# A vision tower with a selective scan: one run of 128 scan steps per core, with the decays kept in SBUF

**Trace summary.** How to read it: one execution, slowest core, us unless ns; L and a number is a source line. 1 busy time by engine, 2 the same in 40 slices (tenths; PEclk the granted TensorE clock), 3 DMA queues, 4 the chain that set the end, 5 groups by cost and what they waited for, 6 DMA issues and landing times.

```text
span 7172.2 us, 231916 instructions
## 1 busy us (share of the span) xinstructions
PE 5775.5 (81%) x93472; PEld 4524.1 (63%) x93472; DVE 5365.3 (75%) x3976; ACT 3081.5 (43%) x4248; POOL 4346.0 (61%) x1033
## 2 busy tenths in 40 slices
PE   6588848984988678888976988488848985888889
PEld 5477637772777467766755776377727773677667
DVE  3699859994999589972237998599859995999622
ACT  2344434443444444443423444344434443444433
POOL 0688638881888188840006885488728881888300
PEclk9789978887988878988987889688978987889889
DMA  5877477775777477740058774777657774777300
GB/s 141 215 242 242 161 167 242 242 226 103 244 244 241 91 239 241 241 142 2 4 137 223 240 245 142 185 244 241 206 121 243 242 243 78 249 245 241 125 2 5
DMA packets 547011, 1313.95 MB, mean 183 GB/s; under 512 B 188345, under 2 KB 266370, under 8 KB 535170
## 3 DMA queue, kind: packets, MB, share of 16 engines
q1 hardware_dynamic: 546834, 1311.52, 60.3%
HBM read 1247.78 MB, written 63.34 MB: 183 GB/s over the span
## 4 chain that ended last, share of the span: by engine, by line
PE 52%; DVE 11%; issue 11%; SPq 9%; DMA 7%; POOL 5%; ACT 4%; DVEq 0%; ACTq 0%; POOLq 0%
PE ps L544 22%; PE ps L529 10%; DVE big L1046 10%; DMA ring<-dtx_home 5%; POOL ring L1195 5%; SPq L332 4%; PE ps L694 4%; PE ps L685 3%; ACT ps L811 3%; PE ps L459 2%; SPq L325 2%; SPq L353 2%; PE ps L558 2%; PE ps L476 2%; DMA dt_home<-ring 1%
## 5 line engine op out<-in xcount | busy, mean ns | idle before, releaser
L1195 POOL TENSOR_TENSOR ring<-ring,bcrow 128x2080 f32<-128x2080 f32 x1024 | 4331.1, 4250 | 2361.5 <-DMA ring<-dtx_home 2355.0
L1046 DVE TENSOR_TENSOR_SCAN big<-ps,ring 128x780 f32<-128x780 f32 (+2 forms) x2688 | 4644.8, 1789 | 698.2 <-POOL ring L1195 507.9
L811 ACT ACTIVATE ps<-ps 128x780 f32<-128x780 f32 (+2 forms) x2688 | 2168.2, 816 | 3044.7 <-PE ps L529 3044.6
L544 PE MATMUL ps<-big,cw 128*32 128x64 f32 x66560 | 2836.9, 304 | 10.2 <-DVE big L1046 10.0
L529 PE MATMUL ps<-dtr,aw 19*128 19x130 bf16 (+2 forms) x19072 | 1617.5, 224 | 1181.9 <-DVE big L1046 646.2
L544 PEld LDWEIGHTS ps<-big,cw 128*32 128x32 f32 x66560 | 2256.3, 131 | 242.7 <-issue 72.2
L529 PEld LDWEIGHTS ps<-dtr,aw 19*128 19x128 bf16 x19072 | 1136.3, 100 | 1743.8 <-DVE big L1046 899.9
L1164 DVE SCALAR_TENSOR_TENSOR ring<-ps,ring 104x128 f32<-104x128 f32 x320 | 90.2, 344 | 363.2 <-PE ps L694 363.2
L895 ACT ACTIVATE z<-ps,vffn 128x416 f32<-128x416 f32 x320 | 193.9, 607 | 271.5 <-PE ps L685 250.2
L694 PEld LDWEIGHTS ps<-big,z 128*104 128x104 f32 x2560 | 287.2, 170 | 21.7 <-issue 20.3
L694 PE MATMUL ps<-big,z 128*104 128x128 f32 x2560 | 291.7, 273 | 0.0
(11 more groups left out here) (155 smaller groups left out, 2374.5 us busy)
## 6 DMA issues: line engine op xcount, KB each, us to landing
ring<-dtx_home SPq DMA_DIRECT2D x4096, 260.0 KB, 3.8
dtr<-dt_home SPq DMA_DIRECT2D x1536, 48.8 KB
big<-in_x SPq DMA_DIRECT2D x48, 784.0 KB, 8.2
xc_home<-big SPq DMA_DIRECT2D x8, 2080.0 KB, 9.6
dtx_home<-big SPq DMA_DIRECT2D x32, 520.0 KB, 11.4
dt_home<-big SPq DMA_DIRECT2D x64, 260.0 KB, 11.5
xcg<-xc_home SPq DMA_DIRECT2D x128, 130.0 KB, 4.6
aw<-a_home SPq DMA_DIRECT2D x576, 8.0 KB
```

What stands on the lines that cost most here:

```text
L544: mm = nc.tensor.matmul(ps[32 * (st % 4):32 * (st % 4) + 32, 6, part_of * 128 + b * HD:part_of * 128 + (b + 1) * HD], cw[:, 32 * t + 24 - ...
L811: nc.scalar.activation(unit_ring(b, u), unit_ring(b, u), ACT.Exp).then_inc(a_ready, 1)
L1046: nc.vector.tensor_tensor_scan(states[b][:, unit_cols(b, u)], unit_ring(b, u), ring[:, unit_cols(b, u)], 0.0, ALU.mult, ALU.add)\
L1195: nc.gpsimd.tensor_tensor(slot, slot, b_row, ALU.mult).then_inc(b_ready, 1)
```

**Old kernel.**

| | before |
|---|---|
| time, median of 3 (lowest to highest) | 7209.83 us (7207.59 to 7227.13) |
| profiled execution: its own time / its span | 7173.98 us / 7172.2 us |
| VectorE busy; the scans' part of it | 5365.3 us (75%); 4644.8 us |
| TensorE matmul busy | 5775.5 us (81%) |
| GpSimd busy; the products with B | 4346.0 us (61%); 4331.1 us |
| ScalarE busy | 3081.5 us (43%) |
| DMA, mean over the span | 183 GB/s, 1313.95 MB |
| mean granted TensorE clock | 0.861 |

**Task.**

```python
xm, z = split(x @ in_w)                       # 128 -> 2 x 256
xc = silu(causal_conv(xm, cw, 4 taps) + cb)
B, C = split(xc @ xw)                         # 2 x 64 per token
dt = softplus(xc @ dw + db)                   # 256 per token
A = -exp(alog)                                # 256 x 64
# for every token, in order, from h = 0:
h = exp(dt[..., None] * A) * h + (dt * xc)[..., None] * B[:, None, :]   # 256 x 64 states
y = einsum('bdn,bn->bd', h, C) + D * xc
out = layer_norm((y * silu(z)) @ ow + x) * g + b
```

**Patch.** All 64 images of a layer are scanned in one run: 4 layers times 32 groups make 128 steps, in one software pipeline over the layers. Beside the scans of step s the same engines make the projections, convolution (as four shifted products on TensorE), silu, dt, B and C of group s + 3, and the output projection and norm of group s - 1; x, z, xc, B and C go through DRAM. Silu is made from exponentials and logarithms, so that one table serves ScalarE throughout. The weights of all layers are prepared beside the embedding. The decays are written to SBUF, 16 pairs in a slot, two slots; a scan takes 16 pairs (2080 columns) instead of 5 to 7. GpSimd also makes four small operations of 260 columns per step (`dt_sum`, `dt_times_x`, `rest`, `low`). Attention and experts stay in two halves, one after the other at the end.

```diff
-UNITS = [[7, 7, 6, 6, 6] * 2, [7, 7, 6, 6, 6, 6, 6, 5, 5, 5, 5]]
+STEPS = LAYERS * NG          # NG = 32
+LEAD = 3
+SC = SLOT * GT               # 16 * 130
+FILLS = [6, 6, 4]
+        decay = sb("decay", [128, 2 * SC])
...
+        def fill_tile(k, j):
+            t, n = (3 * k + j) % 2, FILLS[j] // 2 * GT
+            return ps[:, 2 * t:2 * t + 2, 0:n]
+        def decay_tile(k, j):
+            at, n = k % 2 * SC + sum(FILLS[:j]) * GT, FILLS[j] * GT
+            return decay[:, at:at + n].rearrange("p (b c) -> p b c", b=2)
+        def slot(ap, k):
+            return ap[:, k % 4 * SC:(k % 4 + 1) * SC]
...
 # ScalarE
-                        nc.scalar.activation(unit_ring(b, u), unit_ring(b, u), ACT.Exp).then_inc(a_ready, 1)
+            def decays(s, k, j):
+                if j == 0:
+                    act.wait_ge(scanned, s * 8 + (k + 7))
+                act.wait_ge(filled, s * NF + (3 * k + j + 1 + NF))
+                nc.scalar.activation(decay_tile(k, j), fill_tile(k, j), ACT.Exp).then_inc(a_ready, 1)
...
 # VectorE
-                        nc.vector.tensor_tensor_scan(states[b][:, unit_cols(b, u)], unit_ring(b, u),
-                                                     ring[:, unit_cols(b, u)], 0.0, ALU.mult, ALU.add)\
+            def scan(s, k):
+                if k % 4 == 0:
+                    dve.wait_ge(y_done, s * 2 + (k // 4 + 1))
+                dve.wait_ge(a_ready, s * NF + (3 * k + 5))
+                dve.wait_ge(b_ready, s * 8 + (k + 1))
+                nc.vector.tensor_tensor_scan(slot(states[k // 4], k), slot(decay, k % 2), slot(ring, k), 0.0,
+                                             ALU.mult, ALU.add).then_inc(scanned, 1)
...
 # GpSimd
-                            slot = ring[:, k * T:(k + 1) * T].rearrange("p (d t) -> p d t", t=GT)
-                            nc.gpsimd.tensor_tensor(slot, slot, b_row, ALU.mult).then_inc(b_ready, 1)
+            def drive(s, par, k):
+                if k == 0:
+                    pool.wait_ge(bc_ld, s * 16 + 16)
+                pool.wait_ge(dtx_ld[k % 4], s * 128 + (k // 4 * 64 + 64))
+                row = bcin[:, par, 0, 0:GT].unsqueeze(1).broadcast_to([128, SLOT, GT])
+                at = slot(ring, k).rearrange("p (d t) -> p d t", t=GT)
+                nc.gpsimd.tensor_tensor(at, at, row, ALU.mult).then_inc(b_ready, 1)
+            def dt_times_x(r, par):
+                pool.wait_ge(dt_ready, r + 1)
+                need(pool, dtx_st, r * 16)
+                nc.gpsimd.tensor_tensor(dtx[:], dt[:], pack[:, par, 2:4, 0:GT], ALU.mult).then_inc(dtx_ready, 1)
...
 # TensorE: new beside the scans, per step (a group of 130 tokens)
+            def in_x(r, par, h):
...
+                for shift in range(TAPS):
+                    now, then = images(px[:, h * GT:(h + 1) * GT])[:, :, shift:], images(xs)[:, :, 0:SEQ - shift]
+                    mm = nc.tensor.matmul(now, W["x"][:, h, TAPS - 1 - shift, :], then, start=(shift == 0),
+                                          stop=(shift == TAPS - 1), skip_group_check=True)
...
 # VectorE's order of work in a step
+            def run(s, par, L, g):
...
+                scan(s, 0)
+                scan(s, 1)
+                if tail_post:
+                    scale_out(s - 2)
+                scan(s, 2)
+                scan(s, 3)
+                if has_pre:
+                    conv_x(r, pr)
+                scan(s, 4)
+                scan(s, 5)
+                if has_post:
+                    gate_sums(s - 1)
+                if has_pre:
+                    silu_z(r, pr)
+                scan(s, 6)
+                scan(s, 7)
+            layer_steps(run, dve.Fori)
```

More of the change, by code:

```diff
@@ L62 @@
 GT = GI * SEQ
-NG = HB // GI
+GP = 132
+NG = B // GI
+NH = HB // GI
+STEPS = LAYERS * NG
+LEAD = 3
+X0 = 16 * (LEAD + 3)
 HD = 64
-UNITS = [[7, 7, 6, 6, 6] * 2, [7, 7, 6, 6, 6, 6, 6, 5, 5, 5, 5]]
-NU = sum(len(u) for u in UNITS)
 SLOT = 16
-SETS, ST = 10, 13
-TURNS_OF_SUMS = (SETS + 3) // 4 * ST
+SC = SLOT * GT
+FILLS = [6, 6, 4]
+NF = 8 * len(FILLS)
+SETS, ST = 12, 11
+RW = 2 * ST
+TURNS = SETS // 4 * ST
 KD = 19
-AHEAD = NU + 3
 NPAR = 2 * TAPS + 2 + 2 + 2 + 2 * NST
@@ L170, in bass_vit_tower @@
[L170 to L178, removed]
+        he_st, xe_st = sem("he_st"), sem("xe_st")
@@ L185, in bass_vit_tower, with need @@
         hid_mm, hid_done = sem("hid_mm"), sem("hid_done")
[L186 to L189, removed]
+        exp_mm, exp_added, acc_step = sem("exp_mm"), sem("exp_added"), sem("acc_step")
+        piece_done, out_st = sem("piece_done"), sem("out_st")
+        def need(eng, what, count):
+            if not isinstance(count, int) or count > 0:
+                eng.wait_ge(what, count)
@@ L230, in unit_ring, with flat @@
[L230 to L241, removed]
+        def flat(t):
+            return t[:].rearrange("p h t -> p (h t)")
@@ new lines, in decay_tile, with layer_steps @@
+        def decay_tile(k, j):
[3 more added lines that the diff above has]
+            return ap[:, k % 4 * SC:(k % 4 + 1) * SC]
+        def layer_steps(run, loop):
+            for L in range(LAYERS):
+                for g in range(3):
+                    run(NG * L + g, (NG * L + g) % 2, L, g)
+                with loop(0, 13) as i:
+                    for u in range(2):
+                        run(i * 2 + (NG * L + 3 + u), (3 + u) % 2, L, None)
+                for g in range(29, NG):
+                    run(NG * L + g, g % 2, L, g)
@@ L243, in bass_vit_tower, with stages, layer_of @@
+        def stages(s):
+            if not isinstance(s, int):
+                return True, True, True, True
+            return s >= 1, s >= 2, s + LEAD < STEPS, 1 <= s < STEPS - LEAD + 1
+        def layer_of(n, L, g, ahead):
+            return (n // NG) if g is not None else L
         class Group:
@@ L279, in _ @@
[L279 to L290, removed]
@@ new lines, in store_prep @@
+            def store_prep(L):
+                sp.wait_ge(prep_done, L + 1)
+                sp.dma_start(wp_home[L], wp).then_inc(wp_st, 16)
+                sp.wait_ge(a_step, 6 * L + 6)
+                for k in range(3):
+                    for i in range(3):
+                        row = (3 * k + i) * 2
+                        sp.dma_start(a_home[L, row:row + 2].rearrange("e d n -> d e n"),
+                                     awide[k][:].rearrange("p (e n) -> p e n", e=2)).then_inc(a_st, 16)
@@ new lines, in _, with load_x, store_dtx @@
+            for q in range(4):
+                load_a(0, q)
+            store_half(1)
+            sp.wait_ge(he_st, 16 * HALVES)
+            sp.wait_ge(xe_st, 16 * HALVES)
+            def load_x(r, par):
+                row = sp.snap(r)
+                need(sp, px_ld, r * 16)
+                need(sp, pack_st, r * 16)
+                need(sp, x_st, r * 16)
+                sp.dma_start(pack[:, par, 4, 0:GT], x_home[ds(row, 1)].rearrange("o d t -> (o d) t")).then_inc(px_ld, 16)
+            def store_dtx(r):
+                row = sp.snap(r)
+                sp.wait_ge(dtx_ready, r + 1)
+                sp.dma_start(dtx_home[ds(row, 1)].rearrange("o e d t -> d (o e) t"), dtx[:]).then_inc(dtx_st, 16)
@@ new lines, in store_x, with load_drive @@
+            def store_x(p):
+                row = sp.snap(p + NG)
+                sp.wait_ge(x_out, p + 1)
+                sp.dma_start(x_home[ds(row, 1)].rearrange("o d t -> (o d) t"), xo[:]).then_inc(x_st, 16)
+            def load_drive(s, k):
+                row = sp.snap(s)
+                sp.wait_ge(scanned, s * 8 + (k + 5))
+                for half in range(2):
+                    d, n = k * SLOT + half * SLOT // 2, SLOT // 2 * GT
+                    at = k % 4 * SC + half * n
+                    for e in range(2):
+                        sp.dma_start(ring[e:128:2, at:at + n],
+                                     dtx_home[ds(row, 1), e, d:d + SLOT // 2, :]
+                                     .rearrange("o d t -> o (d t)").broadcast_to([NST, n])).then_inc(dtx_ld[k % 4], 16)
@@ new lines, in load_dt, with load_bc @@
+            def load_dt(s, q):
+                row = sp.snap(s)
+                for k in range(3):
+                    sp.dma_start(dtr[32 * q + 6 * k:32 * q + 6 * k + 6, :],
+                                 dt_home[ds(row, 1), :, 32 * q:32 * q + 32, :]
+                                 .rearrange("o r d t -> (o r) (d t)")).then_inc(dtr_ld[q], 16)
+            def load_bc(s, par):
+                row = sp.snap(s)
+                sp.wait_ge(pack_st, s * 16 + 32)
+                sp.dma_start(bcin[:, par], zx_home[ds(row, 1), :, 5:7].rearrange("o d k t -> (o d) k t"))\
+                    .then_inc(bc_ld, 16)
@@ new lines, in load_zx @@
+            def load_zx(p):
+                row = sp.snap(p)
+                sp.dma_start(zxin[:], zx_home[ds(row, 1), :, 0:5].rearrange("o d k t -> (o d) k t")).then_inc(zx_ld, 16)
+            sp.wait_ge(zeroed, 5)
+            load_x(0, 0)
+            for r in range(LEAD):
```

(349 more changed lines are left out.)

1066 lines of the change are left out of this document (471 added, 595 removed).

**Forecast.** VectorE's scans and GpSimd's products were taken to shut each other out, 71.1 us a step; 128 steps make 9,100 us, plus about 280 and twice about 410 outside, giving 10,200 us, between 8,700 and 10,900.

**Outcome.** New time over old: 1.405, so slower.

The kernel after takes 10,138.7 us (median of 4, 10,135.83 to 10,140.19) against 7,211.6 us before: a ratio of 1.405 (95% interval 1.403 to 1.408). It is 2,927 us slower.

What follows compares the result with a forecast made beforehand.

Steps and rivals of the forecast that it cites:

- The step's sum: One step of the scan pipeline: VectorE's scans 35.0, GpSimd's products 34.0 and small operations 2.1 add to 71.1 us.
- What lies outside the steps: Before and after the scans: embedding and pipeline filling about 280 us, then twice attention and experts, about 410 us each.
- The expected gain: Between the scan stretches of the kernel before: the change takes 155 us off the path, eight times.
- VectorE's other operations and the new work of the other engines: Within a step: VectorE's other operations, some 2 us, fit beside GpSimd's products; TensorE and DMA nearly full.
- The other side: Scans and products do not exclude each other: about 39 us a step, kernel about 6,100 us; faster given 0.30.

**Why the prediction was right.**

**Main cause.** The change moved the decays from PSUM to SBUF, so that the scan reads two SBUF operands, and such a scan and a GpSimd operation that reads SBUF do not run at the same time: the one that starts second stands until the first is done. In the kernel after, the scan of 2080 columns takes 4.46 us at the shortest and 8.28 at the median, the product 4.21 and 8.42. In the kernel before, changing only that operand of the scan to SBUF took 11,016 us in place of 7,202. With the product cut to a sixteenth and the operands left in SBUF, the kernel after took 6,547 us with scans of 4.68 us; with the decays back in PSUM, scanned in three parts from two tiles, 8,198 us with products of 4.24 us. The Trainium skill (SBUF — State Buffer, Who interferes with whom) says that a VectorE instruction with two SBUF inputs contends with a GpSimd instruction that reads SBUF, and not with one that only writes it; these runs agree, the second half by a GpSimd fill of 1,950 columns, added to the kernel with the cut product: its 1.74 us (median) ran beside scans of 4.68 us without delay to either.

**The step's sum** was put at 35.0 us of scans, 34.0 of products and 2.1 of small operations, 71.1 in all; measured 69.9. The sum of the shortest lengths seen is 8 x 4.46 + 8 x 4.21 + 2.7 = 72.1, so about 2 us a step still overlap: the instruction that waits has its start behind it (a scan that waited ended 4.35 us after the product, where the shortest scan takes 4.46).

**What lies outside the steps** was put at 280 us ahead and 820 us behind; measured 307 and 887, 94 us more together. The 820 were two times 410, read from the end of the kernel before; but its last scan ended near 6,717 us of 7,172, not 6,740, so 455 us followed it there, output projection and norm included. The steps were put 156 us too high (9,100 against 8,944) and the rest 94 too low, and by luck the two errors partly cancel: the predicted 10,200 us are 0.6% above the measured 10,139.

**The expected gain did arrive.** Before, 7,172 us were 128 x 38.1 = 4,877 us of groups and 2,295 us of the rest; after, 8,944 us of steps and 1,193 us of the rest. The stages between the scans gave back about 1,100 us; the steps took about 4,070.

**VectorE's other operations and the new work of the other engines** were said to fit beside the products. They do: between 4,000 and 5,000 us GpSimd's products never waited for an operand, while VectorE still waited 131 us at its scans; ScalarE is busy 35% and TensorE 62% of the span.

**The other side** was a kernel without exclusion, at 39 us a step and 6,100 us. With the product cut to a sixteenth, a step took 41.9 us and the kernel 6,547 us, so the rest of the new pipeline runs not far above that estimate. What it would do with the full product and no exclusion is not shown: with the decays in PSUM the full product ran beside the scans, but a step took 54.7 us there, probably for want of more than two PSUM tiles, which no run tested.

**What to carry to other kernels.**

Where VectorE and GpSimd share the work, ask of every VectorE operation how many of its input tensors lie in SBUF. For the scans here, one input in PSUM let GpSimd's products run beside them, and two in SBUF made the times of the two engines add; other VectorE operations were not tried. In a trace this looks like a slow instruction, not like a wait: look at the shortest against the median length of the same form, and at whether an end on one engine comes one full operation after an end on the other. A move from PSUM to SBUF can cost more than everything it makes room for: here about 4,070 us against 1,100.

**What the runs showed of the hardware.**

- A GpSimd operation that reads SBUF pays for what is left of the scan it meets, whatever its own size: 260 columns took 0.69 us alone and 4.9 us behind a scan, so many small GpSimd operations beside long scans are dear where GpSimd is the limit.
- Writing alone is not shut out: with the product cut to a sixteenth, 1,950 columns that GpSimd only wrote took 1.71 to 1.85 us in all 1,024 cases, beside scans whose median stayed at 4.68 us, as without the fills.
- The scan costs nearly the same from either memory: 2080 columns with both operands in SBUF take 4.46 us at the shortest, and the 2.0 ns a column and 0.2 us of scans of 650 to 910 columns with one operand in PSUM make about 4.4.
- The mean granted TensorE clock, as a share of full speed, fell from 0.861 to 0.729 in the kernel after and was 0.894 with the product cut to a sixteenth, in which TensorE was busy 86% of the span and not 62%. It came back when GpSimd's product alone was shortened, and TensorE is 8% of the chain that ended last in the kernel after, so the lower clock goes with the waiting and is not the main cause of the loss.
